# Routed experts of the first layer: two tiles at a time, weights stationary in the first product, the chosen first matrix copied by DMA

## The edit

The stage now takes 17 pairs of tiles, 256 rows each. The first product is turned round: blocks of 128 hidden columns of the expert's first matrix are the stationary operand, the pair's 256 tokens stream, and the hidden values come out already transposed. The bias becomes the bias operand of ScalarE's Relu, and the eight transposes of a tile are gone. The stationary blocks are read at fixed addresses: SyncE copies the chosen expert's matrix (high and low parts, 2 MB) within SBUF for every pair, to one of two buffers that the shared expert's weights have left, in four DMAs of 512 KB with runs of 1 KB. The second product is made of matmuls of 256 columns. The zeros are written in four parts, issued at pairs 2, 5, 8 and 11.

```diff
-S0 = (NT + 1) * P
-NTILE = NT + 1
+S0 = (NT + 2) * P
+NPAIR = (NT + 2) // 2
+ORDER = list(range(NPAIR))
...
-        hsT = hS[:, 0].rearrange("p t n -> p (t n)").rearrange("p (q i t n) -> p q i t n", q=2, i=2, t=T2)
-        V2 = tmp[:].rearrange("p b d -> p (b d)")
-        hid2 = work[:, 0:16 * P].rearrange("p (i h n) -> p i h n", i=2, h=HT0)
-        y2 = hid[:, 0].rearrange("p (q d) -> p q d", q=2)
+        W2 = 2 * P
+        hsT = hS[:].rearrange("p i t n -> p (i t n)").rearrange("p (q i t n) -> p q i t n", q=2, i=2, t=T2)
+        hid2 = hid[:].rearrange("p q n -> p (q n)").rearrange("p (q n) -> p q n", q=4)
+        hidh2 = work[:, 0:3 * TOK].rearrange("p (i n) -> p i n", i=6)
+        hidl2 = work[:, 3 * TOK:6 * TOK].rearrange("p (i n) -> p i n", i=6)
+        y2 = tmp[:].rearrange("p (q k) d -> p q k d", q=2)
+        now1 = (w1, w2[:].rearrange("p h i n -> p (h i n)").rearrange("p (t i n) -> p t i n", t=T2, i=2))
...
             sp.wait_ge(sent, 16 * NT)
-            sp.wait_ge(zsent, 16)
+            sp.wait_ge(zsent, 16 * 2)
+
+            def slab(name, i):
+                return dram[name][ORDER[i] * W2:(ORDER[i] + 1) * W2].rearrange("(k p) d -> p k d", p=P)
 
             def load(i):
-                reach(sp, pt_in, i - 3)
-                sp.dma_start(hr[:, i % 4], dram["ffn_rows"][i * P:(i + 1) * P]).then_inc(rows_in[i % 4], 16)
+                reach(sp, pt_in, i - 1)
+                sp.dma_start(hr[:, 2 * (i % 2):2 * (i % 2) + 2], slab("ffn_rows", i)).then_inc(rows_in[i % 2], 16)
 
             def store(i):
-                sp.wait_ge(pv_y, PY(i, "out"))
-                sp.dma_start(dram["ffn_out"][i * P:(i + 1) * P], y2[:, i % 2]).then_inc(stored[i % 2], 16)
-            for i in range(4):
-                load(i)
-            for i in range(NTILE):
-                if i + 4 < NTILE:
-                    load(i + 4)
-                store(i)
-            sp.wait_ge(zero_out, 16)
-            sp.wait_ge(stored[0], 16 * ((NTILE + 1) // 2))
-            sp.wait_ge(stored[1], 16 * (NTILE // 2))
+                sp.wait_ge(pv_y, i + 1)
+                sp.dma_start(slab("ffn_out", i), y2[:, i % 2]).then_inc(stored[i % 2], 16)
+            sp.wait_ge(endv, EV(0, "n0u"))
+            n0 = sp.value_load(n0u[0:1, 0:1], min_val=0, max_val=B * S)
+
+            def choose(i):
+                if i == 0:
+                    sp.wait_ge(ups, step(NC - 1, HT0 - 1))
+                elif i == 1:
+                    sp.wait_ge(downs, step(NC - 1, HT0 - 1))
+                else:
+                    sp.wait_ge(pt_up, HT0 * (i - 1))
+                e = n0 <= ORDER[i] * W2
+                for g in range(4):
+                    cols = slice(g * 2 * P, (g + 1) * 2 * P)
+                    sp.dma_start(now1[i % 2][:, :, :, cols].bitcast(F32), rw1[:, bass.ds(e, 1), :, :, cols].rearrange("p o t i n -> p (o t) i n").bitcast(F32)).then_inc(now_in[i % 2][g], 16)
+            load(0)
+            load(1)
+            choose(0)
+            for i in range(NPAIR):
+                if i + 1 < NPAIR:
+                    choose(i + 1)
+                if i:
+                    store(i - 1)
+                if i + 2 < NPAIR:
+                    load(i + 2)
+            store(NPAIR - 1)
+            sp.wait_ge(zero_out, 16 * 4)
...
+            act.copy(b1e[:], X[:, 3, 8:24].rearrange("p (e h) -> p e h", e=2)).then_inc(sa, 1)
...
-                reach(act, pt_up, i - 1)
-                act.copy(hsT[:, i % 2, 0].rearrange("p t n -> p (t n)"), X[:, 3, 0:D]).then_inc(pa_in, 1)
-
-            def hid_high(i):
-                act.wait_ge(pt_h, i + 1)
-                for g in range(2):
-                    act.activation(hid2[:, 0, 4 * g:4 * g + 4].rearrange("p h n -> p (h n)"), X[:, g], ACT.Relu).then_inc(pa_h, 1)
+                reach(act, pt_up, HT0 * (i - 1))
+                act.copy(hsT[:, i % 2, 0].rearrange("p t n -> p (t n)"), X[:, 3]).then_inc(pa_in, 1)
+
+            def hidden2(i, h):
+                n = HT0 * i + h
+                act.wait_ge(pt_up, n + 1)
+                if h == 0:
+                    act.wait_ge(pv_b, i + 1)
+                reach(act, pv_lo, n - 3)
+                act.activation(hid2[:, n % 4], Y[:, n % 3, 0:W2], ACT.Relu, bias=b1of[:, i % 2, h:h + 1]).then_inc(pa_h, 1)
+                reach(act, pt_down, n - 5)
+                act.wait_ge(pa_h, PH(n, "relu"))
+                act.copy(hidh2[:, n % 6], hid2[:, n % 4]).then_inc(pa_h, 1)
             in_high(0)
-            in_high(1)
-            for i in range(NTILE):
-                if i == 4:
-                    act.wait_ge(endv, EV(0, "zero"))
-                    act.dma_start(dram["rows"].rearrange("(p q) (i r) -> p (q i) r", p=P, i=2),
-                                  zeros.unsqueeze(1).to_broadcast([P, 2 * SLOTS // P, ROW // 2])).then_inc(zero_out, 16)
-                hid_high(i)
-                if i + 2 < NTILE:
-                    in_high(i + 2)
+            for i in range(NPAIR):
+                if i in (2, 5, 8, 11):
+                    if i == 2:
+                        act.wait_ge(endv, EV(0, "zero"))
+                    part = slice((i - 2) // 3 * SLOTS // 4, ((i - 2) // 3 + 1) * SLOTS // 4)
+                    act.dma_start(dram["rows"][part].rearrange("(p q) (i r) -> p (q i) r", p=P, i=2),
+                                  zeros.unsqueeze(1).to_broadcast([P, SLOTS // 2 // P, ROW // 2])).then_inc(zero_out, 16)
+                for h in range(HT0):
+                    hidden2(i, h)
+                    if h == 4 and i + 1 < NPAIR:
+                        in_high(i + 1)
...
-            def bias(i, e):
-                v.wait_ge(pt_up, i + 1)
-                reach(v, pt_h, i)
-                if i == 0:
-                    v.wait_ge(rp, NC)
-                v.tensor_tensor(V2, Y[:, 2 * (i % 2):2 * (i % 2) + 2].rearrange("p a n -> p (a n)"),
-                                b1rows[:, bass.ds(e, 1), :].rearrange("p o n -> p (o n)"), ALU.add).then_inc(pv_v, 1)
-
-            def hid_low(i):
-                for g in range(2):
-                    v.wait_ge(pa_h, 2 * i + g + 1)
-                    v.scalar_tensor_tensor(out=hid2[:, 1, 4 * g:4 * g + 4].rearrange("p h n -> p (h n)"), in0=X[:, g], scalar=0.0,
-                                           in1=hid2[:, 0, 4 * g:4 * g + 4].rearrange("p h n -> p (h n)").bitcast(F32),
-                                           op0=ALU.max, op1=ALU.subtract).then_inc(pv_h, 1)
+            def bias_of(i):
+                reach(v, pa_h, PH(HT0 * (i - 1) - 1, "relu"))
+                e = n0 <= ORDER[i] * W2
+                v.tensor_copy(b1of[:, i % 2], b1e[:, bass.ds(e, 1), :].rearrange("p o n -> p (o n)")).then_inc(pv_b, 1)
+                return e
+
+            def low2(i, h):
+                n = HT0 * i + h
+                v.wait_ge(pa_h, PH(n, "hi"))
+                v.tensor_tensor(hidl2[:, n % 6], hid2[:, n % 4], hidh2[:, n % 6].bitcast(F32), ALU.subtract).then_inc(pv_lo, 1)
 
             def out(i, e):
-                v.wait_ge(pt_down, i + 1)
+                v.wait_ge(pt_down, HT0 * (i + 1))
                 reach(v, stored[i % 2], 16 * (i // 2))
-                v.tensor_tensor(y2[:, i % 2], X[:, 2, 0:D], krow[:, bass.ds(e, 1), :].rearrange("p o n -> p (o n)"), ALU.add).then_inc(pv_y, 1)
-                v.wait_ge(pv_y, PY(i, "row"))
-                v.tensor_tensor(y2[:, i % 2], y2[:, i % 2], X[:, 2, D:2 * D], ALU.add).then_inc(pv_y, 1)
+                o = (X[:, 2] if i % 2 == 0 else Y[:, 3]).rearrange("p (k d) -> p k d", k=2)
+                v.tensor_tensor(y2[:, i % 2], o, krow[:, bass.ds(e, 1), :].to_broadcast([P, 2, D]), ALU.add).then_inc(pv_y, 1)
             in_low(0)
-            in_low(1)
             result(NC - 1)
             v.wait_ge(krow_v, KV(0, "row1"))
-            last = None
-            for i in range(NTILE):
-                e = n0 <= i * P
-                bias(i, e)
-                if i:
-                    out(i - 1, last)
-                hid_low(i)
-                if i + 2 < NTILE:
-                    in_low(i + 2)
+            v.wait_ge(sa, SA(0, "b1e"))
+            last, e = None, bias_of(0)
+            for i in range(NPAIR):
+                for h in range(HT0):
+                    low2(i, h)
+                    if h == 1 and i:
+                        if i == 1:
+                            v.wait_ge(rp, NC)
+                        out(i - 1, last)
+                    if h == 4 and i + 1 < NPAIR:
+                        in_low(i + 1)
                 last = e
-            out(NTILE - 1, last)
+                if i + 1 < NPAIR:
+                    e = bias_of(i + 1)
+            out(NPAIR - 1, last)
...
             def rows_in_(i):
-                pe.wait_ge(rows_in[i % 4], 16 * (i // 4 + 1))
+                pe.wait_ge(rows_in[i % 2], 16 * (i // 2 + 1))
                 reach(pe, pv_in, i)
                 if i == 0:
                     pe.wait_ge(endv, EV(0, "zero"))
                 for t_ in range(T2):
```

(119 more changed lines are left out.)

## The program it belongs to

```python
D_MODEL, HIDDEN, N_ROUTING = 256, 1024, 2
xf = x.reshape(-1, D)                                  # 4096 tokens
top1 = jnp.argmax(softmax(xf @ gate_w.T), axis=-1)
one_hot = jax.nn.one_hot(top1, N_ROUTING)
masked = xf[None] * one_hot.T[:, :, None]
h = relu(jnp.einsum('end,edh->enh', masked, w1) + b1[:, None, :])
expert_out = jnp.einsum('enh,ehd->end', h, w2) + b2[:, None, :]
shared = relu(xf @ sw1 + sb1) @ sw2 + sb2
return expert_out.sum(axis=0) + shared
...
```

## Where the time went without the edit

| part of the page | value |
|---|---|
| span of the profiled execution | 1381.6 us |
| time of the kernel, median of three | 1385.71 us |
| TensorE busy | 1197.1 us, 87% |
| VectorE busy | 828.1 us, 60% |
| ScalarE busy | 550.6 us, 40% |
| routed stage, first product from first to last start | 391.2 to 608.4 us |
| TensorE busy from 425 to 600 us | 174.6 of 175 us, granted clock 1.00 |
| `a_xn<-ffn_rows`, 128 KB, issue to landing, median | 2.2 us |
| `ffn_out<-f_hid`, 128 KB, issue to landing, median | 1.7 us |
| `expert_rows<-a_mem` (the zeros), 10,320 KB, issue to landing | 91.1 us |

### Profiler output for the unedited kernel

The page is one execution under the profiler, slowest core; times in us unless marked ns, Lnnn a source line. Parts: engine busy times, 40 slices in busy tenths (PEclk is TensorE's granted clock), DMA queues, the critical chain, the costliest instruction groups (busy, mean ns, idle before and its releaser), DMA issues. The chain is left out here.

```text
span 1381.6 us, 21045 instructions
## 1 busy us (share of the span) xinstructions
PE 1197.1 (87%) x7224; PEld 1057.1 (77%) x7224; DVE 828.1 (60%) x1718; ACT 550.6 (40%) x1011; POOL 541.4 (39%) x396
## 2 busy tenths in 40 slices
PE   4889999999999999982777888755999799999995
PEld 3668888888888888871666776644887699999994
DVE  1455776655445555545677888865555566666662
ACT  3335566544221111212253434423443355555552
POOL 2222334222200000006664224220567378888886
PEclk9869999999999999995888899966999899999998
DMA  7001110101109971113111000005444667767662
GB/s 260 31 19 40 35 46 17 46 16 28 35 20 136 166 121 39 40 28 132 32 31 47 16 15 15 31 16 169 157 165 155 169 149 161 162 163 169 148 122 39
DMA packets 107260, 116.99 MB, mean 85 GB/s; under 512 B 12574, under 2 KB 98046, under 8 KB 107058
## 3 DMA queue, kind: packets, MB, share of 16 engines
q1 hardware_dynamic: 63954, 70.94, 17.0%
q0 software_dynamic: 21552, 33.91, 11.2%
q10 hardware_dynamic: 21680, 11.16, 6.2%
HBM read 69.29 MB, written 46.55 MB: 84 GB/s over the span
## 5 line engine op out<-in xcount | busy, mean ns | idle before, releaser
L2274 POOL DMA_INDIRECT out<-expert_out,ew_idx x80 | 139.7, 1746 | 34.4 <-issue 20.4
L1315 POOL DMA_INDIRECT gathered<-ffn_out,slots x32 | 35.9, 1122 | 237.7 <-POOLq L251 226.3
L243 PE MATMUL X<-expert_hin,ew_h 128*128 128x320 f32 (+1 forms) x384 | 120.7, 314 | 2.4 <-DVE expert_hin L1877 1.7
L244 PE MATMUL X<-expert_hin,ew_h 128*128 128x320 f32 (+1 forms) x384 | 119.8, 312 | 0.0
L245 PE MATMUL X<-expert_hin,ew_l 128*128 128x320 f32 (+1 forms) x384 | 119.7, 312 | 0.0
L2283 POOL DMA_INDIRECT ew_gains<-batch_gates,ew_batch x80 | 90.4, 1131 | 43.9 <-issue 22.9
L650 ACT ACTIVATE f_parts<-X 128x512 fp32r<-128x512 f32 x66 | 35.8, 595 | 179.3 <-PE X L1153 179.3
L799 DVE TENSOR_TENSOR f_parts<-f_hid,f_parts 128x512 fp32r<-128x512 f32 x64 | 58.0, 907 | 81.6 <-ACT f_parts L571 81.5
L1145 PE MATMUL Y<-rw,f_hS 128*128 (+1 forms) x396 | 100.5, 402 | 0.0
L1163 PE MATMUL X<-rw,f_parts 128*128 (+1 forms) x264 | 93.9, 394 | 1.5 <-DVE f_parts L908 1.5
L2025 POOL DMA_INDIRECT expert_rows<-x,slot x64 | 66.5, 1038 | 58.2 <-DVE x L2135 38.5
(11 more groups left out here) (394 smaller groups left out, 3527.5 us busy)
## 6 DMA issues: line engine op xcount, KB each, us to landing
expert_rows<-a_mem ACTq DMA_DIRECT2D x1, 10320.0 KB, 91.1
ew_rows<-expert_rows SPq DMA_DIRECT2D x16, 645.0 KB, 4.5
ew_raw<-in_L_ffn_w_gate SPq DMA_DIRECT2D x16, 352.0 KB
ew_raw<-in_L_ffn_w_up SPq DMA_DIRECT2D x16, 352.0 KB
a_xn<-ffn_rows SPq DMA_DIRECT2D x33, 128.0 KB, 2.2
ffn_out<-f_hid SPq DMA_DIRECT2D x33, 128.0 KB, 1.7
staging<-in_L_ffn_w SPq DMA_DIRECT2D x8, 512.0 KB, 3.6
x_residual<-c_x SPq DMA_DIRECT2D x8, 512.0 KB, 2.9
```

What stands on the lines that cost most here:

```text
L243: pe.matmul(out, wh, xh, start=start, stop=False)
L244: pe.matmul(out, wh, xl, start=False, stop=False)
L2274: pool.indirect_dma_start(dram["out"], bass.IndirectOffsetOnAxis(idx[:, un.q, j:j + 1], 0), sw.out[:, un.q, j, :], None, compute_op=ALU.ad ...
```

## Forecast, written ahead of the run

TensorE was taken to bound the routed stage, with DMA beside the zeros making it wait: -19 us on TensorE and +34 us of waits gave +15 us, likeliest 1400 us, range 1366 to 1442 us.

## Measured

New time over old: 0.9956, so close to no change.

The changed kernel takes 1379.38 us, the median of twelve runs (1375.20 to 1382.60), against 1385.57 us (1380.74 to 1390.07) for the kernel before on the same chip. The ratio is 0.9956, 95% interval 0.9941 to 0.9971: 6.2 us faster, where 14 us slower was forecast.

What follows compares the result with a forecast made beforehand.

Steps and rivals of the forecast that it cites:

- That TensorE bounds the stage, and the sum there: Routed stage: TensorE sets the time; 33 tiles of 6.70 us become 17 pairs of 11.9 us, giving back 19 us.
- The rate of the DMA engines: Pairs beside zeros: queues together move 275 packets per us, so three pairs ask 48 us where TensorE wants 36.
- The waits of TensorE for its weights: Pairs beside zeros: most excess DMA becomes waits for weight copies, 8 to 12 us in each of four groups.
- The forecast's way to the other side: Copies within SBUF overtake the zeros, TensorE hardly waits: nearly 19 us kept, 1368 us; chance of over 0.3% faster 0.33.
- The row load beside the zeros: Routed stage: a row load took 11.9 us to land beside the zeros, so queues don't share well; no separate cost.
- ScalarE and VectorE behind TensorE: Routed stage: both engines have about 8 us of work per pair, by estimate, and stay behind TensorE.

## Afterwards

### Why the prediction was wrong

**The main cause.** The change gave TensorE 24.6 us and lost 20.5 us of it at four waits for row loads (the loads of a pair's 256 rows from `ffn_rows`), one beside each part of the zeros: 15.4 us of waiting and 5.1 us behind the waits, most of it at a lower clock. With the zeros issued after the last pair, and all else as changed, the stage took 202.2 us; it was 226.8 us before the change and 222.7 us after it. With the row load moved ahead of the weight copies and the store, which gives it a lead (from issue to first use) of 22.6 us in place of 11.0, the stage took 203.8 us and the whole kernel 1358.5 us, against 1385.5 us for the kernel before: nearly the full gain, with the zeros still under way.

**That TensorE bounds the stage, and the sum there: right in kind, short by 5.8 us.** The forecast was 33 tiles of 6.70 us against 17 pairs of 11.9 us, 221.1 - 202.3 = 18.8 us saved. A pair measured 11.73 us, which makes 2.9 us over 17 pairs. The other 2.9 us are the end of the stage: before, 226.8 - 221.1 = 5.7 us stood beside the tiles' sum, as the last tile, with no other tile's work to fill its waits, took 12.2 us to its output; after, it is 202.2 - 199.4 = 2.8 us. The forecast counted no end at all.

**The rate of the DMA engines: wrong, and the step that turned the sign.** The forecast took 275 packets per us, seen while the zeros ran, as what all the queues can move together, and so let three pairs with a part of the zeros ask for 48 us of DMA in 36 us of TensorE. The zeros alone run at 261 packets per us; together with the copies and the rows 385 per us were moved, 308 GB/s. At 385 per us the forecast's three pairs, some 13,100 packets, take 34 us and fit into the 36. The Trainium skill, page "DMA: Bandwidth & Descriptors", section Specifications, puts the fabric's ceiling at 435 GB/s; the 308 GB/s of this mix, and the 344 GB/s in the busiest slices of the copies with no zeros beside them, lie below it. A rate that is read while one stream fills its queue is the pace of that stream until another stream has been seen beside it.

**The waits of TensorE for its weights: wrong.** From that excess 34 us of them were forecast, 8 to 12 us beside each part of the zeros. In the changed kernel there are none, and 0.8 us with the row load put first. The copies of a pair start a whole pair ahead, and that was enough even beside the zeros. The forecast's way to the other side, that TensorE hardly waits for its weights and nearly all of the gain is kept, is what happened to the copies; its 1368 us missed the rows.

**The row load beside the zeros: read, and left out of the sum.** The forecast quoted that a row load took 11.9 us to land there, and drew from it only that the queues don't share well. The kernel before issued the load of a tile 12.7 us ahead (at 411.46 us, for transposes at 424.13 us) and just got by: TensorE waited 0.4 us for rows in the whole stage. The changed kernel issues the loads that came late 9.6 to 11.0 us ahead, for 256 KB, and they land after 13.4 to 16.1 us. Setting the new leads against the old landing of 11.9 us names the place of the waits, though at only 1 to 2 us each; lead against landing for each of the four loads gives 2.4, 3.2, 5.3 and 4.3 us, and the measured waits are 2.4, 3.2, 5.4 and 4.4 us.

**What the landing depends on: my first theory was wrong too.** I took the copies, which are in the same queue ahead of the load, for half of the cause. With the copies of pairs 2 to 16 left out the four waits were still 16.2 us, against 15.4 us; with the zeros moved behind the pairs and the copies left in, there was none. So the zeros are enough by themselves, and the copies are not. But the way is not the same: with the copies there, the load's queue and the zeros' queue moved 254 packets each from 421 to 423 us, and the load stood behind the copies; without them its queue moved none for about 7 us. That both end in waits of about the same length is not explained.

**ScalarE and VectorE behind TensorE: right.** They are busy for 7.5 and 4.8 us of an undisturbed pair of 11.7 us.

**The clock: not foreseen.** Behind the three longer waits, of 3.2 to 5.4 us, the matmuls of 256 columns stand 0.21 us apart instead of 0.12, the lower of the two levels, 1.2 against 2.4 GHz, and the pairs there take 1.5 to 1.8 us more than the wait explains. Behind the wait of 2.4 us the granted clock stayed at 1.00.

The sum as measured: -24.6 us on TensorE, +15.4 us of waits and +5.1 us behind them, 4.9 of these behind the three waits with the slower clock, makes -4.1 us in the stage; the kernel as a whole became 6.2 us faster, and the 2 us outside the stage were not pursued.

### What to carry to other kernels

When a change puts bulk traffic beside small loads, compare for each small load its lead, from issue to first use, with its landing time beside that traffic; total bandwidth can be ample and the load still late. A load whose buffer is free goes ahead of bulk copies and of stores that wait for results: here that alone took the kernel from 1379.4 to 1358.5 us. And the rate of DMA that a profile shows in a busy stretch is not yet a limit of the engines: here another stream beside it raised it from 275 to 385 packets per us.

### What the runs showed of the hardware

- A DMA that is issued while another queue's long DMA runs may get nothing at first. With the weight copies left out, SyncE's queue q1 moved no packet in the five microseconds behind its store and load while the zeros' queue q10 moved 1,604 (421 to 427 us), and a load of 256 KB took 15.8 us in place of 3.0; beside each of the other three parts of the zeros q1 stood still for 6 us and more. In the changed kernel, copies issued 0.5 us before a part of the zeros (416.40 and 416.86 us) did share: 1,988 packets of q1 and 2,196 of q10 from 416 to 428 us. Why the late comer waits was not settled.
- The Trainium skill, page "DMA: Bandwidth & Descriptors", section "Queues, rings and completion order", says that each engine goes round robin between the queue rows that it has work for. The copies beside the zeros agree with it, at 254 packets of each queue from 421 to 423 us; the five microseconds without a packet of q1 don't, unless q1 had no work on the engines yet, and the measurement decides what a load beside the zeros costs.
- Copies of 1 KB runs within SBUF went at up to 344 GB/s in the busiest slices of the run whose zeros came after the last pair, and a copy of 512 KB landed there in 5.0 us (median).
- The 256-column matmuls, each with a new stationary operand, stand 0.12 us apart for a whole pair of 11.7 us; the weight loads, with records of 0.19 us each, lie beside the matmuls.
